# The last stage of a two-layer graph network: order of features, biases, joins, normalization and stores

## The diff under test

ScalarE recomputes the features of two blocks a step, so that they take 13 steps, and VectorE adds the biases at drain steps 3, 6, 9, 12 and 15. TensorE waits for features and biases chunk by chunk, inside `project`. `join_rows` computes the left rows ahead of the four wide end rows and signals them with a semaphore of their own; `pack` comes ahead of `carry`. In `scale_rows` the normalization of a chunk precedes the square root of the next one. A one-column square root (`warm`) is called at a drain step, and each store of a chunk is issued as two, of 112 and 13 partitions.

```diff
@@ -1717,9 +1717,10 @@
         for c in range(self.PARTS):
             b = c * CHUNK
             sp.wait_ge(self.finished, c + 1)
-            sp.dma_start(self.net.out[b * NODES:(b + CHUNK) * NODES, :].rearrange("(b p) d -> p b d", p=NODES),
-                         self.net.closed[0:NODES, b:b + CHUNK, :]).then_inc(self.stored, 16)
-        sp.wait_ge(self.stored, 16 * self.PARTS)
+            rows = self.net.out[b * NODES:(b + CHUNK) * NODES, :].rearrange("(b p) d -> p b d", p=NODES)
+            for p in (slice(0, EVEN), slice(EVEN, NODES)):
+                sp.dma_start(rows[p, :, :], self.net.closed[p, b:b + CHUNK, :]).then_inc(self.stored, 16)
+        sp.wait_ge(self.stored, 32 * self.PARTS)
 
     def turn_weights(self, pe):
         pe.transpose(self.turned_at(0), self.net.w_out[:, :], self.net.ident[:, :]).then_inc(self.w_turned, 1)
@@ -1728,7 +1729,7 @@
         act.wait_ge(self.w_turned, 1)
         act.copy(self.wt[:, :], self.turned_at(0)).then_inc(self.w_copied, 1)
 
-    def project(self, pe, carried, parts):
+    def project(self, pe, carried, parts, again, biased):
         net = self.net
 
         def turn(b):
@@ -1740,6 +1741,8 @@
         def add(b):
             c = b // CHUNK
             if b % CHUNK == 0:
+                pe.wait_ge(again, (c + 1) * CHUNK)
+                pe.wait_ge(biased, c + 1)
                 if c == len(self.SUMS) - 1:
                     pe.wait_ge(carried, parts)
                 if c >= len(self.SUMS):
@@ -1781,9 +1784,9 @@
         for c in range(self.PARTS):
             if c + 1 < self.PARTS:
                 copies(c + 1)
-            deviation(c)
             if c:
                 normal(c - 1)
+            deviation(c)
         normal(self.PARTS - 1)
 
     def measure_rows(self, dve):
@@ -1908,6 +1911,8 @@
         u = sb("u", [SEQ + 1, R, D], F32)
         a = sb("a", [SEQ + 1, SEQ], F32)
         lefts = sb("lefts", [PART, D], F32)
+        warm = sb("warm", [P, 1], F32)
+        lefts_summed, = sems(nc, "h1", "lefts_summed")
         ps = net.psum
         LOGITS, BACK, ATTN = BANK, BANK + P, BANK + 3 * P
         TURNED, COEF, LEFTS, ENDS = 2 * BANK, 3 * BANK, 2 * BANK + P, 3 * BANK
@@ -2104,10 +2109,11 @@
                 act.activation(drop[:, :], drop[:, :], ACT.Exp, scale=-1.0).then_inc(fallen, 1)
 
             def carry(c):
-                act.wait_ge(summed, c + 1)
+                act.wait_ge(lefts_summed, c + 1)
                 if there(c - 1):
                     act.wait_ge(kept, c * 16)
                 act.copy(lefts[:, :], ps[0:PART, LEFTS:LEFTS + D]).then_inc(taken, 1)
+                act.wait_ge(summed, c + 1)
                 act.copy(vr[SEQ:SEQ + 1, 0:R - 1, 0:D],
                          ps[0:1, ENDS:ENDS + BANK].rearrange("p (r d) -> p r d", d=D))
                 act.copy(vr[SEQ:SEQ + 1, R - 1, 0:D], ps[0:1, LAST_END:LAST_END + D]).then_inc(carried, 1)
@@ -2132,13 +2138,12 @@
                     exponentials(b - 1)
                 if s % RING == 2 and there(b - 1) and within(b - 1, BATCHES):
                     move(b - 1)
+                if s == 6 and there(c + 1) and within(c + 1, PARTS):
+                    pack(c + 1)
                 if s == 6 and there(c) and within(c, PARTS):
                     carry(c)
-                if s >= 6 and there(c + 1) and within(c + 1, PARTS):
-                    if s == 6:
-                        pack(c + 1)
-                    if s == 7:
-                        take_sizes(c + 1)
+                if s == 7 and there(c + 1) and within(c + 1, PARTS):
+                    take_sizes(c + 1)
                 if s == 0 and there(c) and within(c, PARTS):
                     fall(c)
                 if there(n - 4) and within(n - 4, L1.steps):
@@ -2147,12 +2152,14 @@
                     next_index(n, s, unit)
                 if isinstance(n, int) and n == L1.steps + W_TURN + 1:
                     close.take_weights(act)
-                if isinstance(n, int) and 0 <= n - L1.steps < NB:
-                    i = n - L1.steps
-                    if i == 0:
+                if isinstance(n, int) and n >= L1.steps:
+                    if n == L1.steps:
                         act.wait_ge(queries, L1.steps)
-                    act.activation(net.h[:, i, :], net.x[:, i, :], ACT.Relu, bias=net.shift[:, i:i + 1],
-                                   scale=net.rstd[:, i:i + 1]).then_inc(again, 1)
+                    for i in range((n - L1.steps) * 2, min((n - L1.steps) * 2 + 2, NB)):
+                        act.activation(net.h[:, i, :], net.x[:, i, :], ACT.Relu, bias=net.shift[:, i:i + 1],
+                                       scale=net.rstd[:, i:i + 1]).then_inc(again, 1)
+                if isinstance(n, int) and s == 2 and unit == PARTS + 1:
+                    act.activation(warm[:, :], net.eps[:, :], ACT.Sqrt)
 
             over_units(act, L1.steps, step, PEELED)
             close.scale_rows(act)
@@ -2310,8 +2317,8 @@
                         shares(c)
                     if s == 3:
                         scaled_rows(c)
-                if isinstance(n, int) and n >= L1.steps and (n - L1.steps) % CHUNK == CHUNK - 1:
-                    biases((n - L1.steps) // CHUNK)
+                if isinstance(n, int) and n > L1.steps and (n - L1.steps) % 3 == 0 and n - L1.steps <= 3 * NB // CHUNK:
+                    biases((n - L1.steps) // 3 - 1)
 
             def biases(c):
 
@@ -2390,10 +2397,11 @@
             def join_rows(c):
                 pe.wait_ge(scaled, c + 1)
                 settle(pe, passed_chain)
+                pe.matmul(ps[0:1, LAST_END:LAST_END + D], a[:, SEQ - 1:SEQ], u[:, R - 1, :], start=True, stop=True)
                 for r in range(R):
-                    pe.matmul(ps[0:PART, LEFTS:LEFTS + D], a[:, 0:SEQ:2], u[:, r, :], start=(r == 0),
-                              stop=(r == R - 1))
-                pe.matmul(ps[0:1, LAST_END:LAST_END + D], a[:, SEQ - 1:SEQ], u[:, R - 1, :], start=True, stop=True)
+                    last = pe.matmul(ps[0:PART, LEFTS:LEFTS + D], a[:, 0:SEQ:2], u[:, r, :], start=(r == 0),
+                                     stop=(r == R - 1))
+                last.then_inc(lefts_summed, 1)
                 pe.matmul(ps[0:1, ENDS:ENDS + BANK], a[:, SEQ - 1:SEQ],
                           u[:, 0:R - 1, :].rearrange("p r d -> p (r d)"), start=True, stop=True).then_inc(summed, 1)
 
@@ -2428,9 +2436,7 @@
             over_units(pe, L1.steps, step, PEELED)
             pe.wait_ge(prod_ready, L1.steps)
             pe.wait_ge(msg_ready, L1.steps)
-            pe.wait_ge(again, NB)
-            pe.wait_ge(biased, NB // CHUNK)
-            close.project(pe, carried, PARTS)
+            close.project(pe, carried, PARTS, again, biased)
 
 
 # ---- launch: one core; inputs and outputs as the reference has them ----
```

## The program it belongs to

```python
h = jnp.maximum(_layernorm(x, axis=-1), 0.0)
x = x + _L1_gnn_ref(h, ...)
# inside _L1_gnn_ref: per relation r
#   logits, softmax over the edges of a destination node, out += segment_sum(attn * v)
out = out @ out_proj_w.T + out_proj_b
h = out + node_embeddings            # node_embeddings is h above
mu = h.mean(-1, keepdims=True)
var = ((h - mu) ** 2).mean(-1, keepdims=True)
return (h - mu) / jnp.sqrt(var + LN_EPS) * ln_gamma + ln_beta
```

## The kernel as it stood

| | |
|---|---|
| time before, median of 3 runs | 2590.78 us (2584.82 to 2593.92) |
| the profiled execution: its own time, its span | 2575.05 us, 2572.7 us |
| granted TensorE clock, mean | 0.655 of full speed |
| TensorE busy (matmuls) | 2049.7 us, 80% |
| GpSimd busy | 1718.0 us, 67% |
| VectorE busy | 1674.6 us, 65% |
| ScalarE busy | 1203.6 us, 47% |

### One profiled run, no edit

The page is one execution under the profiler, slowest core; times in us unless marked ns, Lnnn a source line. Parts: engine busy times, 40 slices in busy tenths (PEclk is TensorE's granted clock), DMA queues, the critical chain, the costliest instruction groups (busy, mean ns, idle before and its releaser), DMA issues. The chain is left out here.

```text
span 2572.7 us, 54823 instructions
## 1 busy us (share of the span) xinstructions
PE 2049.7 (80%) x11789; PEld 1677.7 (65%) x11790; DVE 1674.6 (65%) x3743; ACT 1203.6 (47%) x3809; POOL 1718.0 (67%) x1787
## 2 busy tenths in 40 slices
PE   4799989999999999964856778777787777778774
PEld 2688888999899889854434555555555555555553
DVE  5667666444444444456657777777777777787764
ACT  4444444444444444435734444454445445454454
POOL 3677777777777777720027777777777777777771
PEclk9555555555555555567876777777767777777776
DMA  6544444444444444450699666666666666666651
GB/s 162 144 118 129 122 120 123 128 130 129 130 129 130 130 129 132 142 86 2 252 322 280 164 160 159 159 161 158 160 159 157 160 157 159 159 156 159 158 121 37
DMA packets 278266, 377.84 MB, mean 147 GB/s; under 512 B 69924, under 2 KB 216657, under 8 KB 278211
## 3 DMA queue, kind: packets, MB, share of 16 engines
q0 software_dynamic: 84560, 235.19, 34.7%
q1 hardware_dynamic: 189946, 140.21, 19.9%
q10 hardware_dynamic: 3708, 1.84, 0.3%
HBM read 321.30 MB, written 57.39 MB: 147 GB/s over the span
## 5 line engine op out<-in xcount | busy, mean ns | idle before, releaser
L1945 POOL DMA_INDIRECT kv_<-kv,idx_ x912 | 876.2, 961 | 477.6 <-issue 262.4
L1259 POOL DMA_INDIRECT kv<-kv,idx x808 | 792.2, 980 | 259.6 <-issue 234.0
L1379 PE MATMUL psum<-msg,oh 128*128 128x128 f32 x1616 | 610.5, 481 | 37.0 <-issue 34.1
L2340 PE MATMUL psum<-q,oht_ 128*128 x2736 | 360.0, 255 | 222.7 <-DVE prod_ L2173 197.2
L2340 PEld LDWEIGHTS psum<-q,oht_ 128*128 128x128 bf16 x2736 | 262.4, 104 | 345.5 <-issue 283.5
L1379 PEld LDWEIGHTS psum<-msg,oh 128*128 128x128 f32 x1616 | 425.3, 322 | 62.4 <-issue 62.3
L1326 DVE TENSOR_TENSOR prod<-kv,psum 128x512 f32<-128x512 f32 x202 | 138.8, 687 | 457.5 <-DMA kv<-kv,idx 453.4
L1381 PEld LDWEIGHTS psum<-msg,oh 128*128 128x128 f32 x1616 | 429.7, 325 | 0.0
L2372 PE MATMUL psum<-msg_,oh_ 128*48 128x144 f32 x1824 | 346.5, 354 | 16.5 <-ACT oh_ L2124 12.4
L1381 PE MATMUL psum<-msg,oh 128*128 128x8 f32 x1616 | 343.5, 286 | 0.0
L1369 PE MATMUL psum<-q,oht 128*128 x2424 | 306.8, 299 | 43.3 <-DVE prod L1326 41.9
(11 more groups left out here) (324 smaller groups left out, 2414.3 us busy)
## 6 DMA issues: line engine op xcount, KB each, us to landing
rows_<-key_rows SPq DMA_DIRECT2D x228, 128.0 KB, 3.9
rows<-local_rows SPq DMA_DIRECT2D x202, 128.0 KB, 3.3
table<-out_ SPq DMA_DIRECT2D x228, 78.8 KB
kv<-qkv SPq DMA_DIRECT2D x25, 660.0 KB
kv_<-kv,idx_ POOLq DMA_INDIRECT x912
kv<-kv,idx POOLq DMA_INDIRECT x808
q_parts<-q_parts SPq DMA_DIRECT2D x25, 480.0 KB
q<-q_parts SPq DMA_DIRECT2D x25, 480.0 KB, 7.5
```

The lines of the kernel that those rows point to most:

```text
L1259: pool.indirect_dma_start(kv[:, s, i, :], None, net.kv0, bass.IndirectOffsetOnAxis(ap=idx[:, s, i:i + 1], axis=0))\
L1379: pe.matmul(net.psum[:, cols(blocks[i] * D, D)], oh[:, s, i, :], msg[:, s, i, 0:D], start=False, stop=False, skip_group_check=True)
L1945: pool.indirect_dma_start(kv[:, s, i, :], None, net.kv1, bass.IndirectOffsetOnAxis(ap=idx[:, s, i:i + 1], axis=0))\
L2340: last = pe.matmul(ps[:, i * D:(i + 1) * D], oht[:, o, i * P:(i + 1) * P], q1[:, cols(groups[i] * (3 * D) + part * D, D)], start=(part == ...
```

## Timing with the edit

Change in run time: -0.43%.

The kernel after takes 2577.36 us (median of 8 runs, 2575.21 to 2581.37), the kernel before on the same chip 2590.95 (8 runs, 2583.34 to 2593.92). The ratio is 0.9957, with a 95% interval of 0.9945 to 0.997: 11.1 us less, between 7.8 and 14.3.

What follows compares the result with a forecast made beforehand. A chain of small waits, no engine busy throughout, bounds the last 85 us; 4.8 + 1.3 + 3.0 + 2.5 - 0.6 = 11.0 us gives 2579.8 us, 2572 to 2587 in 8 cases of 10.

Steps and rivals of the forecast that it cites:

- The gap ahead of the close stage: Between last carry and close stage: with features and biases done earlier and waits by chunk, the stage starts as the carry ends, 4.8 us.
- The cost of the drain: Ahead of the second-last join: ScalarE has up to two more features of some 0.4 us, a loss of 0.6 us.
- The left rows' signal and the joins' new order: In the joins: the left rows' signal serves a gather not needed before the last chunk, so it gains nothing.
- The table load: Before the close stage's first square root: the 1.28 us load moves into the wait for the last join, 1.3 us.
- The chunks: In the close stage: normalization runs beside VectorE's statistics, 1.0 us for each of three chunks, 3.0 us gained.
- The clock: Close stage, a follow-up's rival: TensorE's clock, not the order, sets chunk intervals, staying near 4.3 us near 1.00; no chance given.
- The store: After the last addition, 7.7 us of store alone: a split into 112 and 13 partitions uses more DMA engines, 2.5 us.
- Waits by chunk: Start of the close stage: TensorE's waits taken by chunk, counted within the 4.8 us gap, with no size of their own.
- The way to slower: In 29 looped joins: pack waits for border rows, GpSimd starves some 0.7 us each, 20 us, ending at 2600 us; slower 0.06.
- the 4.2 counted: Start of the close stage: the 4.8 us of the closed gap less 0.6 us for ScalarE's additional features.

## Afterwards

### Why the forecast of 11.0 us came out near 11.1

The main cause: the time left the last 87 us of the kernel, behind VectorE's last multiplication with gathered keys (the common point of the times below). That stretch went from 86.69 to 74.36 us and to 73.90 in a second profile of the same kernel, against a total of 11.1 us less (7.8 to 14.3). The loop before it shows no gain: the joins' reordering is the only edit that acts there, and alone it gave a ratio of 0.9999 (0.9988 to 1.001). Three parts of the change share the gain: the order of ScalarE's work in the chunks (4.0 us), the split stores (3.3 to 3.6) and an earlier start of the close stage (2.9, and 4.8 at an equal clock), with the early table load (1.3) beside them.

- **The gap ahead of the close stage, forecast 4.8 us, as features and biases are done before the last carry.** The gap between the last carry and the first copy of the close stage closed, 5.32 us before and 0.02 after. But the start itself moved by only 2.93 us, because the drain grew: the last carry ended 2.4 us later.
- **The cost of the drain, forecast 0.6 us for ScalarE's additional features: this term was too small, 2.4 us in the profile.** The forecast left out two things. One is TensorE's granted clock in the drain, 1.00 in the profile before and 0.51 and 0.56 in the two after: 16 message products took 4.02 us instead of 2.13. With one store for each chunk the drain is the same, but its clock was 1.00, and the close stage began 1.8 us earlier (39.97 us against 41.79). That is 4.75 us earlier than before, more than the forecast of 4.8 less 0.6. The other is a pair of bias additions on VectorE, which now stands ahead of the second-last join's shares. At a clock of 1.00 these shares began at 16.11 us before and at 17.34 with the change's drain. With four of the five pairs placed behind that join's scaled rows they began at 16.70. So the pair took 0.6 us, and the features the 0.6 that were forecast, or 0.9 against the 15.80 us of the kernel before with only the joins reordered. Another pair, between the shares and the scaled rows, is not new: the rows came 3.72 us behind the start of the shares in both kernels. With the four pairs moved the close stage began 2.9 us earlier (37.11 against 39.97), and that kernel's ratio was 0.9932 (0.9918 to 0.9946); most of that gain was there to be had before the change.
- **The left rows' signal and the joins' new order, forecast nothing.** That holds for the loop, by the ratio of 0.9999. In the drain, in the one profile of a kernel with that edit alone, the last carry came 1.0 us earlier than before, both at a clock of 1.00. This takes back part of what the features and the pair cost: at that clock the last carry of the change's drain is 0.5 us later than before.
- **The table load, forecast 1.3 us.** The first interval between chunk statistics went from 4.05 to 2.78 us, 1.27 less, and stayed there when the old order was restored. "ScalarE: Activation LUTs" of the Trainium skill gives about 1283 ns for a table load and about 1380 ns more for a drain with every switch (What ACT_TABLE_LOAD costs). The trace agrees on the load with 1.28 us; no gain beyond the load was measured.
- **The chunks, forecast 3.0 us.** The mechanism held, the size was a quarter too small. With the square root put back ahead of the normalization the five chunks took 32.32 us instead of 28.29: 4.0 us. The second interval gained nothing (5.70 to 5.92 us), since the first normalization waits behind a chunk's copies and the square root now waits behind it. The next two gained 1.44 and 1.49, and 1.16 more came behind the last statistics, where the forecast counted 1.0 for each of three. The clock was no rival: an interval took 5.70 us at a granted clock of 0.87 with the old order, and 4.25 us at 0.88 with the new one.
- **The store, forecast 2.5 us.** The mechanism held, the size was too small again. From the last operation to the end it fell from 7.86 to 4.28 us, and with one store for each chunk it was 7.62 again. The transfer rate rose from some 108 to 221 GB/s and more.
- **Waits by chunk.** In the kernel after, the last bias addition ends at 2539.34 us and TensorE starts its first transposition of the close stage at 2542.37, so a single wait would have done there; only with features one block a step did the waits by chunk help.
- **The way to slower.** `pack` ahead of `carry` was to hold back GpSimd's gathers in 29 joins, 0.7 us each and 20 us in all. No run shows such a cost: the kernel before with the joins reordered, `pack` first, had a ratio of 0.9999, which leaves no room for it.

So the sum was near partly by luck, because its errors cancelled: chunks and stores gave 2.1 us more than was counted for them (4.0 + 3.6 - 3.0 - 2.5), and 0.7 came from the first chunk's products at a higher clock (4.74 us against 5.42), while the start gave 1.3 less than the 4.2 counted. The totals confirm the whole and show no gain in the loop, but they confirm none of the parts. With one store for each chunk, with features one block a step and with the old order of the square root the ratios were 0.9954, 0.9944 and 0.9956, not above the 0.9957 and 0.9961 of the kernel after, where the traces show 3.3, 1.7 and 4.0 us lost. They were not run beside the kernel after on one chip, and each has an interval of some 0.13% (3.4 us) either way. The sizes of the parts rest on the traces, one for each edit; whether the medians of many runs hold them in full stays open.

### What to carry to other kernels

Work that is moved forward out of a final gap lands on an engine that may stand in another chain: look at each engine that gets a share of it, and put the additions behind the instruction that the chain waits for (2.9 us here, most of it in pairs that stood in the chain all along). In an in-order engine, ask of each stage whether the next chunk's small step stands ahead of this chunk's large one. At the end of a kernel, read how many DMA engines the last transfer keeps busy: here a store of 125 partitions left two thirds of them idle, where 112 and 13 kept about nine tenths busy.

### What the runs showed of the hardware

A store of 125 partitions of 512-byte rows moved 108 GB/s at a busy share of 0.3, one of 112 with another of 13 beside it 221 to 251 GB/s at about 0.9. TensorE's granted clock in one short stretch of the drain was at one level in some profiles and at the other in others, also between kernels that are the same up to there; the second-last join came 1.8 us later at the low level (22.86 against 21.04 us, with the same drain).
